# Spacing out the indirect row DMAs on GpSimd, and one batch's reweighing chain moved to VectorE

**Trace summary.** One profiled execution on the slowest core, in us unless ns is written; L12 is line 12 of the kernel. 1 busy time (PEld: TensorE's weight loads), 2 busy tenths in 40 slices (PEclk: granted clock), 3 DMA queues, 4 the chain that ended last, 5 costly groups with the idle time before them and its releaser, 6 DMA issues.

```text
span 1668.4 us, 35235 instructions
## 1 busy us (share of the span) xinstructions
PE 1478.7 (89%) x12938; PEld 930.2 (56%) x12952; DVE 1186.2 (71%) x2666; ACT 821.4 (49%) x1565; POOL 532.2 (32%) x967
## 2 busy tenths in 40 slices
PE   3888988988989699999998999889998998899994
PEld 2666666666666489999884444344444443444431
DVE  4778787877886587456676776677878776778751
ACT  2334433443443133334434565666666666667672
POOL 2332233233222111153312223443433444432223
PEclk8999999999999899999998988899999999999997
DMA  3111111111111267686972333333333333333300
GB/s 110 40 40 43 40 42 40 46 45 38 37 40 30 69 193 223 207 250 204 260 194 62 87 87 85 83 85 82 96 90 93 93 89 88 84 81 84 84 9 13
DMA packets 119083, 152.85 MB, mean 92 GB/s; under 512 B 31348, under 2 KB 83700, under 8 KB 114292
## 3 DMA queue, kind: packets, MB, share of 16 engines
q1 hardware_dynamic: 105992, 120.25, 26.3%
q0 software_dynamic: 12928, 30.43, 6.0%
HBM read 109.01 MB, written 41.09 MB: 90 GB/s over the span
## 4 chain that ended last, share of the span: by engine, by line
PE 52%; DVE 27%; issue 7%; another core or an unknown queue 5%; ACT 4%; SPq 2%; POOL 2%; DMA 1%; DVEq 0%; POOLq 0%; ACTq 0%
PE bank L1778 8%; PE bank L1956 7%; PE bank L1910 7%; DVE nmax L1483 7%; PE bank L1901 7%; DVE P L1178 6%; PE bank L1979 6%; PE bank L1735 3%; ACT P L919 3%; PE bank L1763 2%; PE bank L1678 2%; PE bank L1919 2%; PE bank L2026 1%; PE bank L1795 1%
## 5 line engine op out<-in xcount | busy, mean ns | idle before, releaser
L1483 DVE TENSOR_REDUCE nmax<-bank 128x1 f32<-128x512 f32 (+3 forms) x704 | 433.7, 637 | 153.4 <-PE bank L1956 109.7
L919 ACT ACTIVATE P<-bank 128x512 f32<-128x512 f32 x640 | 371.6, 599 | 251.1 <-PE bank L1979 179.4
L1956 PE MATMUL bank<-KT,QT 76*128 76x512 bf16 (+3 forms) x1024 | 262.9, 315 | 57.7 <-DVE nmax L1483 33.6
L1979 PE MATMUL bank<-QT,KT 78*128 78x512 bf16 (+3 forms) x1024 | 256.7, 314 | 8.8 <-ACT P L919 6.2
L621 POOL DMA_INDIRECT xs_d<-xn,idx x128 | 125.9, 984 | 330.4 <-DVE idx L1158 291.0
L1956 PEld LDWEIGHTS bank<-KT,QT 76*128 76x128 bf16 x1024 | 90.7, 100 | 239.8 <-DVE nmax L1483 131.4
L1178 DVE TENSOR_TENSOR P<-bank,early_w 128x512 f32<-128x512 f32 x256 | 160.8, 684 | 79.2 <-remote 64.3
L1778 PE MATMUL bank<-P,V 128*32 128x512 f32 (+3 forms) x2048 | 201.3, 468 | 0.0
L883 ACT ACTIVATE hr<-bank 128x512 f32<-128x512 f32 x144 | 86.0, 597 | 179.4 <-PE bank L1901 156.3
L1979 PEld LDWEIGHTS bank<-QT,KT 78*128 78x128 bf16 x1024 | 101.9, 102 | 88.4 <-ACT P L919 26.3
L1447 DVE TENSOR_TENSOR hT<-hr 128x512 f32<-128x512 f32 x144 | 97.9, 691 | 67.7 <-ACT hr L883 66.6
(11 more groups left out here) (233 smaller groups left out, 2258.8 us busy)
## 6 DMA issues: line engine op xcount, KB each, us to landing
P<-in_fc SPq DMA_DIRECT2D x72, 256.0 KB
P<-in_proj SPq DMA_DIRECT2D x72, 256.0 KB
QT<-parts_d SPq DMA_DIRECT2D x96, 192.0 KB
parts_d<-parts SPq DMA_DIRECT2D x32, 384.0 KB, 2.5
P<-xs_d SPq DMA_DIRECT2D x72, 128.0 KB
ys_d<-P POOLq DMA_DIRECT2D x72, 128.0 KB
KT<-parts_d SPq DMA_DIRECT2D x64, 128.0 KB
KT<-parts_d SPq DMA_DIRECT2D x32, 192.0 KB
```

The lines of the kernel that those rows point to most:

```text
L919: nc.scalar.activation(P[s % 2][:, u, :], bank[k % 2][:, :], ACT.Exp, scale=float(DH) ** -0.5).then_inc(s_sb, 1)
L1483: nc.vector.tensor_reduce(nmax[:, s // TWO, h:h + TWO * nh - 1:TWO, j], max_bank(n, k)[:, 0:nh * w].rearrange("p (h w) -> p h w", h=nh), A ...
L1956: ins = pe.matmul(max_bank(n, k)[:, i * w:(i + 1) * w], QT[n.p][0:MROWS, h, j * 128:(j + 1) * 128], KT[n.p][0:MROWS, h, 0:w], start=True, ...
L1979: ins = pe.matmul(bank[k % 2][:, c:c + n], KT[b.p][0:SROWS, h, 128 * kb:128 * kb + 128], QT[b.p][0:SROWS, h, 128 * kb:T], start=True, stop ...
```

**Old kernel.**

- median of 3 runs: 1680.39 us
- profiled execution, its own time: 1670.39 us
- span of the profile: 1668.4 us
- PE / DVE / ACT / POOL busy: 89% / 71% / 49% / 32%
- chain that ended last: PE 52%, DVE 27%, issue 7%, another core or an unknown queue 5%, ACT 4%, POOL 2%
- scatters, L621: 128, 984 ns each on POOL
- gathers, L663: 104 + 24, 968 and 1113 ns each on POOL
- DMA engines busy with the software queue: 6.0% of 16 engines' span

**Computes.**

```python
# layer one
xn = layernorm(x)
topk_p, topk_i = top_k(softmax(xn @ router_w.T), 2)
out = sum_e mlp(xn, w_fc[e], w_proj[e]) * combine[:, e]  +  mlp(xn, shared)
x = x + linear_attention(xn) + out
# layer two, the gate of every attention row
stim = probs.sum(-1)
stim_scale = clip(abs(stim), 1e-6)
gate = sigmoid((abs(stim) - 0.5) * 10)
I = stim / stim_scale * (0.1 + 0.9 * gate)
v = w = 0
for _ in range(2):
    v_next = v + dt * (v - v**3 / 3 - w + I)
    w_next = (w + alpha * (v_next + a)) / (1 + alpha * b)
    v, w = clip(v_next, -3, 3), clip(w_next, -3, 3)
probs = probs * (0.5 + 0.5 * sigmoid(v * stim_scale))
probs = probs / (probs.sum(-1) + 1e-8)
x = x + (probs @ v_heads) @ W_out.T + gated_ffn(xn)
```

**Patch.** In layer one the 8 scatters of a batch go out as four pairs, each behind a wait on TensorE's progress in the same batch. In layer two the 8 gathers of a batch go out one at a time, each behind the end of a named score unit (0, 3, 9, 12, 16, 27, 32 and 36 of 40), and the parts of the reweighing chain are placed between them. The reciprocal that the chain needs (`reweigh_scale`) moves from after the 18th to after the 20th row maximum in every turn. For the last batch alone the whole chain is issued on VectorE; the functions are the same, with the engine as a parameter.

```diff
@@ GpSimd, layer one
             def body(b, first, last):
-                scatter(b, range(4))
+                pool.wait_ge(a_ps, b.at(H, G))
+                scatter(b, range(0, 2))
+                pool.wait_ge(pv_done, b.at(SHEETS, 1))
+                scatter(b, range(2, 4))
                 if b.known() + 2 < B:
                     ln_root(b + 2)
-                scatter(b, range(4, 2 * J))
+                pool.wait_ge(pv_done, b.at(SHEETS, 2))
+                scatter(b, range(4, 6))
+                pool.wait_ge(a_ps, b.at(H, H))
+                scatter(b, range(6, 2 * J))
@@ GpSimd, layer two
+            def gather_at(n, b, pieces):
+                for k, u in pieces if within(n) else []:
+                    pool.wait_ge(s_ps, b.at(PASS, u + 1 - PASS * L2))
+                    gather(n, [k])
+
             def body2(b):
+                gather_at(b + 3, b, [(0, 0), (1, 3)])
                 if within(b + 2):
                     ln_root(b + 2)
-                if within(b + 3):
-                    gather(b + 3)
-                if within(b + -1):
-                    fhn_stimulus(b + -1)
-                    fhn_two_steps(b + -1)
-                    fhn_weights(b + -1)
+                gather_at(b + 3, b, [(2, 9), (3, 12)])
+                if within(b + -1) and (b + -1).known() < LAST:
+                    fhn_stimulus(pool, nc.gpsimd, b + -1)
+                gather_at(b + 3, b, [(4, 16)])
+                if within(b + -1) and (b + -1).known() < LAST:
+                    fhn_two_steps(pool, nc.gpsimd, b + -1)
+                gather_at(b + 3, b, [(5, 27)])
+                if within(b + -1) and (b + -1).known() < LAST:
+                    fhn_weights(pool, nc.gpsimd, b + -1)
+                gather_at(b + 3, b, [(6, 32), (7, 36)])
                 if within(b + -1):
                     store_out(b + -1)
@@ VectorE, layer two
                     if m == 16 and before_:
                         y_out(b + -1, 1, (b + -1).p)
                         reweigh_den(b + -1)
-                    if m == 18 and before_:
+                        if (b + -1).known() == LAST:
+                            fhn_stimulus(dve, nc.vector, b + -1)
+                    if m == 20 and before_:
                         reweigh_scale(b + -1)
+                        if (b + -1).known() == LAST:
+                            fhn_two_steps(dve, nc.vector, b + -1)
+                            fhn_weights(dve, nc.vector, b + -1)
```

More of the change, by code:

```diff
@@ L367, in row2, with fhn_last, fhn_stimulus @@
             return bass.ds(b.hi * 2 + (b.p - L2), 1)
+        FS = 16
+        a_, dt_ = abd[:, 0:1], abd[:, 2:3]
+        f0, f1, f2, f3, f4, f5, f6, f7 = [f[:, :, :] for f in fhn]
+        def fhn_last(eng, b, k):
+            eng.wait_ge(fhn_step, b.at(FS, k - FS * L2))
+        def fhn_stimulus(eng, ops, b):
+            eng.wait_ge(fhn_den, b.at(1, 1 - L2))
+            ops.tensor_tensor(f0, yb[b.p][:, :, :, DH], rden[:, :, :], ALU.mult).then_inc(fhn_stim, 1)
+            eng.wait_ge(fhn_stim, b.at(1, 1 - L2))
+            ops.tensor_scalar(f1, f0, 1e-6, None, ALU.max).then_inc(fhn_floor, 1)
@@ new lines, in fhn_two_steps @@
+        def fhn_two_steps(eng, ops, b):
+            eng.wait_ge(fhn_scale, b.at(1, 1 - L2))
+            ops.tensor_tensor(f2, f0, f6, ALU.mult).then_inc(fhn_step, 1)
+            eng.wait_ge(fhn_gate, b.at(1, 1 - L2))
+            ops.tensor_scalar(f4, f3, 0.45, 0.55, ALU.mult, ALU.add).then_inc(fhn_step, 1)
+            fhn_last(eng, b, 2)
+            ops.tensor_tensor(f2, f2, f4, ALU.mult).then_inc(fhn_step, 1)
+            fhn_last(eng, b, 3)
+            eng.wait_ge(setup2, 6)
+            ops.tensor_scalar(f3, f2, dt_, None, ALU.mult).then_inc(fhn_step, 1)
+            fhn_last(eng, b, 4)
+            ops.tensor_scalar(f4, f3, a_, alpha[:, 0:1], ALU.add, ALU.mult).then_inc(fhn_step, 1)
+            fhn_last(eng, b, 5)
+            ops.tensor_scalar(f4, f4, rdamp[:, 0:1], -3.0, ALU.mult, ALU.max).then_inc(fhn_step, 1)
+            fhn_last(eng, b, 6)
+            ops.tensor_scalar(f4, f4, 3.0, None, ALU.min)
+            ops.tensor_scalar(f3, f3, -3.0, 3.0, ALU.max, ALU.min).then_inc(fhn_step, 1)
+            fhn_last(eng, b, 7)
+            ops.tensor_tensor(f5, f3, f3, ALU.mult).then_inc(fhn_step, 1)
+            ops.tensor_tensor(f4, f2, f4, ALU.subtract)
+            fhn_last(eng, b, 8)
+            ops.tensor_tensor(f5, f5, f3, ALU.mult).then_inc(fhn_step, 1)
+            fhn_last(eng, b, 9)
+            ops.tensor_scalar(f5, f5, -1.0 / 3.0, None, ALU.mult).then_inc(fhn_step, 1)
+            fhn_last(eng, b, 10)
+            ops.tensor_tensor(f5, f5, f3, ALU.add).then_inc(fhn_step, 1)
+            fhn_last(eng, b, 11)
+            ops.tensor_tensor(f5, f5, f4, ALU.add).then_inc(fhn_step, 1)
+            fhn_last(eng, b, 12)
+            ops.tensor_scalar(f5, f5, dt_, None, ALU.mult).then_inc(fhn_step, 1)
+            fhn_last(eng, b, 13)
+            ops.tensor_tensor(f5, f5, f3, ALU.add).then_inc(fhn_step, 1)
+            fhn_last(eng, b, 14)
+            ops.tensor_scalar(f5, f5, -3.0, 3.0, ALU.max, ALU.min).then_inc(fhn_step, 1)
+            fhn_last(eng, b, 15)
+            ops.tensor_tensor(f2, f5, f1, ALU.mult).then_inc(fhn_resp, 1)
@@ new lines, in fhn_weights @@
+        def fhn_weights(eng, ops, b):
+            eng.wait_ge(fhn_sig, b.at(1, 1 - L2))
+            ops.tensor_scalar(f4, f3, 0.25, 0.75, ALU.mult, ALU.add).then_inc(fhn_step, 1)
+            fhn_last(eng, b, 16)
+            ops.tensor_tensor(f5, f0, f4, ALU.mult).then_inc(fhn_resp, 1)
+            eng.wait_ge(fhn_resp, b.at(2, 2 - 2 * L2))
+            ops.tensor_scalar(f5, f5, 1e-8, None, ALU.add).then_inc(fhn_sum, 1)
+            ops.tensor_tensor(f4, f4, rden[:, :, :], ALU.mult).then_inc(fhn_weight, 1)
@@ L370, in _ @@
+        LAST = L2 + B - 1
         @block.sync
@@ L664, in gather @@
                                                  bass.IndirectOffsetOnAxis(ap=idx[n.p][:, k:k + 1], axis=0)).then_inc(gathered[n.p], 16)
[L666 to L727, removed]
```

**Outcome.** Faster: a run takes 7.6% less time than it did.

The changed kernel takes 1541.54 us (median of 10 runs, 1539.02 to 1544.72) beside 1669.21 us for the kernel before on the same chips; the ratio is 0.924, with a 95% interval of 0.922 to 0.927. The forecast was counted from 1680.39 us, the median of the first three runs of the kernel before; over ten runs that kernel ranges from 1660.85 to 1690.11 us. The two spans, 1668.4 and 1538.5 us, differ by 129.9 us.

What follows compares the result with a forecast made beforehand. VectorE and TensorE were taken to be in step, neither with slack to hide a stall of both. Gains of 22 + 18 + 3 = 43 us, taken as 40, gave 1640 us, range 1618 to 1668.

Steps and rivals of the forecast that it cites:

- Where the time is lost: Beside bursts of indirect DMAs: VectorE and TensorE stall with no releaser; VectorE's waits 61.2 us in layer one, 38.0 in layer two.
- 1.4 us for each layer-one batch: Layer one: spreading the scatters empties most of the stalls, 16 batches x about 1.4 us = 22 us gained.
- 1.4 us for each layer-two turn: Layer two: spreading the gathers empties most of the stalls, 13 batches x about 1.4 us = 18 us gained.
- The last batch's chain: End of the kernel: 17 operations take 7.6 us on GpSimd, about 4.5 us on VectorE, a gain of 3 us.
- What was taken to be the burst: Both layers: a burst of small descriptors keeps something all engines need, most likely their instructions, from arriving; no separate size.
- The strongest way to the other side: Stall belongs to each indirect DMA; last gather and scatter pair land late, 1 us lost in 29 turns: 1709 us; slower 0.06.

**Why the prediction was wrong: right place, two terms at less than half their size, the clock left out.**

The kernel became 128 us faster where about 40 us was forecast, summed from 22 us in layer one, 18 us in layer two and 3 us at the end. The first two terms failed: by themselves these changes gave 50 and 69 us. The main cause is that GpSimd no longer issues its indirect DMAs in long trains. While such a train runs, TensorE stands with nothing that the profile shows it waiting for, and starts on VectorE and ScalarE that wait for TensorE come late. With only the scatters of layer one split into pairs the kernel took 1609.8 us beside 1659.8 (50 us less); with only the gathers of layer two spaced it took 1590.6 us (69 us less); the last batch's chain gives 4 us more. With layer two's gathers still eight in a row but made plain DMAs it took 1597.3 us beside 1666.9 (70 us less).

**Where the time is lost: right.** The forecast saw VectorE and TensorE stand beside the bursts with no releaser in the profile, and expected the spacing to end it. In the changed kernel such waits, 61 us on VectorE in layer one and 38 us on VectorE and 56.5 us on ScalarE in layer two before, are gone. Their sum is not the loss, though: part of them is waiting that the changed kernel still does, with TensorE named as releaser, and part of the loss never had the label.

**1.4 us for each layer-one batch: too small.** The forecast measured one stall, the 1.9 us by which VectorE's first cut came late, and let a part of it stay. A batch gave 3.2 us (33.0 to 29.8). The trace of before had the second stall: the next four scatters held VectorE for 1.39 us and ScalarE for 3.08 us, both until 255.2, and the small matmuls beside them came in pieces. What gives the size is all that VectorE waits in layer one for scores and for the projections that the rotation reads, whatever the releaser. Between the first and the last batch that was 91.8 us before and is 47.0 us in the changed kernel: 3.0 us less for each of 15 batches. The projections' part, 21.5 us, which the forecast left out, is gone altogether. Before:

```profile
DVE P L1178 <- remote: 61.2, 24, 4.5
DVE t L1051 <- remote: 13.1, 9, 2.0
DVE P L1178 <- PE bank L1735: 9.1, 13, 2.3
DVE t L1051 <- PE bank L1678: 7.1, 6, 2.1
...
DVE t L1053 <- PE bank L1679: 1.3, 3, 1.0
```

The second stall in one batch of the kernel before, on TensorE and on VectorE:

```profile
251.27 0.50 PE L1763 MATMUL bank<-P,V 128*32 128x128 f32 x6 [0.31 <-issue]
252.05 0.39 PE L1763 MATMUL bank<-P,V 128*32 128x128 f32 x2 [0.29 <-issue]
```
```profile
255.24 0.69 DVE L1051 TENSOR_TENSOR t<-bank,rope 128x512 f32<-128x512 f32 x1 [1.39 <-remote]
```

**1.4 us for each layer-two turn: too small.** It came from TensorE's bare idle time, 1.94 us. At the full clock a gather turn gave 2.9 us (46.5 to 43.6). ScalarE, which the forecast did not look at, was held twice in the turn of that gap, 3.0 us each time. While it stands TensorE works off what is ready, so TensorE's own gap shows only part of the loss. All that ScalarE waited in layer two before its exponentials was 247 us (the lines below) and is 179 us in the changed kernel. These 68 us are what the turns with gathers gave as a whole, 16.2 us up to the first output and 51.6 us in the 11 turns behind it.

```profile
ACT P L919 <- PE bank L1979: 179.4, 263, 10.6
ACT P L919 <- remote: 56.5, 21, 3.7
...
ACT P L919 <- issue: 11.2, 15, 2.3
```

**The clock: left out.** After the gap the granted clock fell to 0.50 for about 3 us in the turn looked at, and to 0.87 and 0.90 as a mean over the two worst turns, which took 51.2 and 51.8 us. In the changed kernel each of the 11 gather turns that can be compared has 1.00 and takes 43.6 us. In the kernel before the eight of them below 1.00 lose 20 us beyond the 32 us of bare stalls; TensorE is busy 23 us longer in them for the same matmuls. The Trainium skill's "TensorE: Matmul & The Clock Gate", section What's actually happening, says that the array's clock is gated to half by how busy it has been. This trace agrees for the turn above (0.50 behind a gap of 1.94 us); a turn with a gap of 1.98 us kept 1.00, so a gap is not enough to say which turn pays.

**The last batch's chain: right.** It was put at 3 us, by VectorE's 0.24 us an operation; the last turn gave 4.3 us, since the 17 operations took 4.2 us in place of 7.6 us and the shorter pieces ahead of and behind them also moved. With the chain put back on GpSimd and the gathers spaced the last turn stays at 20.9 us.

**What was taken to be the burst: half right.** The forecast named a burst of small descriptors that keeps instructions from arriving. Length counts: with trains of two, four and eight scatters, a batch takes 29.8, 32.6 and 37.6 us, the last with the clock down to 0.91. Place does not rescue a train: six gathers at the end of the turn still cost it 4.2 us, the clock's fall to 0.96 included. But it is not descriptors or bytes as such: with layer two's gathers made plain, eight in a row of the same size and packet number, the turns took 43.2 us and the kernel 70 us less than the one before. The plain eight take GpSimd 4.33 us, the indirect eight 10 us; which property of the indirect ones does the harm, how GpSimd makes them, how long it is at it or their scattered rows, was not separated.

**What points at TensorE as the engine that is held.** In the batch of the second stall above ScalarE starts two activations that wait for VectorE or for itself on time in mid-burst, while its next, which waits for TensorE, comes 3.08 us later than ScalarE was free, though the profile has the matmuls before it done at 252.4:

```profile
250.83 0.63 ACT L789 ACTIVATE t<-t 128x512 f32<-128x512 f32 x1 [5.27 <-DVE t L1056]
251.49 0.63 ACT L791 ACTIVATE ee<-t 128x512 f32<-128x512 f32 x1
255.20 0.58 ACT L820 COPY oT<-bank 128x512 f32<-128x512 f32 x1 [3.08 <-remote]
```

With eight scatters in a row TensorE's matmuls arrived a few at a time. Both point at TensorE's instruction stream and not at the readers. That is read from the traces; no run isolated it. The Trainium skill's "SBUF — State Buffer", section SBUF: two separate sides, offers another mechanism: GpSimd and VectorE share a port pair that one of them locks. The trace speaks against it as the main cause: VectorE's masking operations take 684 ns each before and 682 ns after, ScalarE is held as well, and TensorE has gaps of its own.

**The strongest way to the other side: did not happen.** It was that each indirect DMA carries its stall with it and that the last ones land late. Singles cost a turn about 0.35 us (43.58 beside 43.23 us with plain ones), and in the whole kernel one wait of 0.3 us ends with a scatter's landing and one of 0.2 us with a gather's.

**What to carry to other kernels.**

Do not issue indirect DMAs in a row from GpSimd beside a TensorE stream of small matmuls: give each, or each pair, a place of its own with a wait on TensorE's progress, and keep the last far enough from its reader. In a profile, look for "remote" ends of waits on several engines that cluster beside the same DMA issues: they show the place, not the size. With only the scatters spaced, ScalarE's "remote" waits in layer two fell from 56.5 to 22.3 us while the turns stayed as long. For the size take all that an engine waits for TensorE in the stage, named or not, on each engine in turn, as the most that can be won, and look at the granted clock of single turns: in this kernel turns of equal work and unequal clock meant that stalls were paid twice.

**What the runs showed of the hardware that was not expected.**

- A train of eight indirect scatters (9.9 us on GpSimd) stretched 32 matmuls of 1.08 us in all to 8.2 us (270.14 to 278.3) and held a VectorE start for 7.5 us. Trains of two showed no such wait.
- Eight plain DMAs of 64 KB in a row on the same engine showed none either, and took GpSimd 552 ns each in place of 968 ns.
- A gap of 1.94 us on TensorE was followed by about 3 us at the 1.2 GHz level in one turn; one of 1.98 us in another turn was not. Turns of the same work took 46.5 us at a mean clock of 1.00 and 51.8 us at 0.90.
- Waits behind such a train are marked "remote" only in part: with trains of four gathers, layer two's turns were 0.9 us longer than with singles, and VectorE's "remote" waits there were 3.8 us in all.
